# Expert blocks with the up weights copied to a fixed buffer and held stationary

## What was changed

VectorE gets a new step, `weights`: it reads the block's expert, and copies that expert's up weights (512, 768 or 512 columns) from `wmoe` into one of two halves of a fixed buffer, `w_up`. In *up* the weights in this buffer are now the stationary operand, 128 columns at a time, and the transposed rows are the moving one, so that the result comes out with the hidden features on the partitions: 4, 6 and 4 fp32 matmuls of 128 columns each. *turn* and its banks are gone, and the up results have three pairs of banks. In A VectorE adds the bias while it takes the result out of PSUM, and ScalarE does the Gelu as one activation of 512 columns, SBUF to SBUF. In B and C VectorE's product goes straight to `aT`, from which down takes it. *down* comes one iteration earlier.

```diff
             def up(n):
                 na, g, b = place(l, n)
-                expert[n] = e = pe.value_load(ebi[g][0:1, b:b + 1], min_val=0, max_val=NE - 1)
+                expert[n] = pe.value_load(ebi[g][0:1, b:b + 1], min_val=0, max_val=NE - 1)
                 pe.wait_ge(m["blockT_taken"], na + 1)
-                if na >= 2:
-                    pe.wait_ge(m["up_taken"], na - 1)
-                x = xTs[:, na % 3, :]
-                if l == 1:
-                    w = wmoe[:, bass.ds(e * (6 * P), 6 * P)].rearrange("p (c g n) -> p g c n", g=2, n=P)
-                    for i in range(2):
-                        mm = pe.matmul(UP[2 * (na % 2) + i][:, 0:3 * P], x, w[:, i, :, :], start=True, stop=True)
-                else:
-                    mm = pe.matmul(UP[2 * (na % 2)][:, :], x, wmoe[:, bass.ds(e * (4 * P), 4 * P)],
-                                   start=True, stop=True)
+                pe.wait_ge(m["up_weights"], na + 1)
+                if na >= 3:
+                    pe.wait_ge(m["act"], na - 2)
+                U = UP[na % 3]
+                for ch in range(H):
+                    for half in range(1 if l == 0 else 2):
+                        w = w_up[:, na % 2, (ch if l == 0 else 2 * ch + half) * P:]
+                        mm = pe.matmul(U[half][:, ch * P:(ch + 1) * P], w[:, 0:P], xTs[:, na % 3, :],
+                                       start=True, stop=True)
                 mm.then_inc(m["up"], 1)
...
-            for it in range(-2, N + 2):
+            for it in range(-2, N + 1):
                 if it + 2 < N:
                     take(it + 2)
                 if 0 <= it + 1 < N:
                     up(it + 1)
-                if 0 <= it - 2:
-                    down(it - 2)
-                if 0 <= it < N:
-                    turn(it)
+                if 0 <= it - 1:
+                    down(it - 1)
...
             def take(n):
                 a.wait_ge(m["blockT"], na + 1)
+                if na >= 3:
+                    a.wait_ge(m["up"], na - 2)
                 a.activation(xTs[:, na % 3, :], XT[:, 0:P], ACT.Copy).then_inc(m["blockT_taken"], 1)
...
             def act(n):
+                a.wait_ge(m["up_taken"], na + 1)
+                if na >= 3:
+                    a.wait_ge(m["down"], na - 2)
+                a.activation(aT[:, na % 3, :], us[:, na % 2, :], ACT.Gelu_apprx_tanh).then_inc(m["act"], 1)
...
+            def weights(n):
+                na, g, b = place(l, n)
+                if b == 0:
+                    dve.wait_ge(prepared, NG * l + g + 1)
+                expert[n] = dve.value_load(ebi[g][0:1, b:b + 1], min_val=0, max_val=NE - 1)
+                if na >= 2:
+                    dve.wait_ge(m["up"], na - 1)
+                dve.tensor_copy(w_up[:, na % 2, 0:wide], wmoe[:, bass.ds(expert[n] * wide, wide)])\
+                   .then_inc(m["up_weights"], 1)
...
                 if l == 0:
                     dve.wait_ge(m["up"], na + 1)
-                    i = dve.tensor_copy(us[:, na % 2, :], U[:, :])
+                    if na >= 2:
+                        dve.wait_ge(m["act"], na - 1)
+                    bias = vsb[:, bass.ds(expert[n] * 4 + vplace["b1"][0], 4)].unsqueeze(2).to_broadcast([P, 4, P])
+                    dve.tensor_tensor(us[:, na % 2, :].rearrange("p (c n) -> p c n", n=P),
+                                      U[0][:, :].rearrange("p (c n) -> p c n", n=P), bias, ALU.add)\
+                       .then_inc(m["up_taken"], 1)
                 else:
                     dve.wait_ge(m["gated"], na + 1 - NG * NBLK[0])
+                    dve.wait_ge(m["down"], na - 2)
+                    dve.tensor_tensor(aT[:, na % 3, 0:H * P], sg[:, na % 2, 0:H * P], U[1][:, 0:H * P], ALU.mult)\
+                       .then_inc(m["act"], 1)
...
-            for it in range(-1, N + 2):
-                if it + 1 < N:
+            for it in range(-2, N + 1):
+                if it + 2 < N:
+                    weights(it + 2)
+                if 0 <= it + 1 < N:
                     product(it + 1)
-                if 0 <= it - 2:
-                    down(it - 2)
+                if 0 <= it - 1:
+                    down(it - 1)
```

More of the change, by code:

```diff
@@ L89 @@
                  "skip_added", "route_done", "moe_scaled", "moe_ready", "moeT"]
-MOE_SIGNALS = ["blockT", "blockT_taken", "up", "gated", "up_taken", "hiddenT", "act", "down", "down_taken"]
+MOE_SIGNALS = ["blockT", "blockT_taken", "up_weights", "up", "gated", "up_taken", "act", "down", "down_taken"]
 def build(nc, fin, iin, consts, vecs, weights, out):
@@ L200, in build @@
         xTs = sb("xTs", [P, 3, P])
-        XT, YB, AT, UP = banks[0], banks[1], banks[2:4], banks[4:8]
+        XT, YB = banks[0], banks[1]
+        UP = [banks[2 + 2 * i:4 + 2 * i] for i in range(3)]
         class Stream:
@@ L249, in build @@
         b2rep = streams[0].squares
+        w_up = streams[1].qx[:, :, :, :, :].rearrange("p a b c q -> p (a b c q)")[:, 0:12 * P]\
+            .rearrange("p (a n) -> p a n", a=2)
         dma_const = sem("dma_const")
@@ L1572, in gate @@
                 a.wait_ge(m["up"], na + 1)
[L1573 to L1580, removed]
+                a.wait_ge(m["act"], na - 1)
+                a.activation(sg[:, na % 2, 0:H * P], UP[na % 3][0][:, 0:H * P], ACT.Silu).then_inc(m["gated"], 1)
             def act(n):
                 na, g, b = place(l, n)
[L1584 to L1596, removed]
+                a.wait_ge(m["up_taken"], na + 1)
+                if na >= 3:
+                    a.wait_ge(m["down"], na - 2)
+                a.activation(aT[:, na % 3, :], us[:, na % 2, :], ACT.Gelu_apprx_tanh).then_inc(m["act"], 1)
             for it in range(-2, N):
@@ L1600, in moe_act @@
                     take(it + 2)
[L1601 to L1604, removed]
+                if 0 <= it + 1 < N:
+                    if l == 0:
+                        act(it + 1)
+                    else:
+                        gate(it + 1)
         def moe_dve(l):
@@ L1608, in moe_dve @@
             N, H = NG * NBLK[l], CHUNKS[l]
+            wide = (4, 6, 4)[l] * P
+            expert = {}
+            def weights(n):
[7 more added lines that the diff above has]
+                   .then_inc(m["up_weights"], 1)
@@ L1610, in product @@
             def product(n):
                 na, g, b = place(l, n)
-                U = UP[2 * (na % 2)]
+                U = UP[na % 3]
                 if l == 0:
                     dve.wait_ge(m["up"], na + 1)
-                    i = dve.tensor_copy(us[:, na % 2, :], U[:, :])
+                    if na >= 2:
[4 more added lines that the diff above has]
+                       .then_inc(m["up_taken"], 1)
@@ L1616, in product @@
                 else:
                     dve.wait_ge(m["gated"], na + 1 - NG * NBLK[0])
[L1618 to L1624, removed]
@@ L1625, in product @@
-                i.then_inc(m["up_taken"], 1)
+                    dve.wait_ge(m["down"], na - 2)
+                    dve.tensor_tensor(aT[:, na % 3, 0:H * P], sg[:, na % 2, 0:H * P], U[1][:, 0:H * P], ALU.mult)\
+                       .then_inc(m["act"], 1)
             def down(n):
                 na, g, b = place(l, n)
[L1629 to L1632, removed]
+                e = expert.pop(n)
@@ L1640, in down @@
                 i.then_inc(m["down_taken"], 1)
+            dve.wait_ge(dma_w["moe"], 32 * (l + 1))
             if l == 0:
                 dve.wait_ge(dma_w["b2"], 16 * NE)
-            for it in range(-1, N + 2):
-                if it + 1 < N:
+            for it in range(-2, N + 1):
+                if it + 2 < N:
+                    weights(it + 2)
+                if 0 <= it + 1 < N:
                     product(it + 1)
-                if 0 <= it - 2:
-                    down(it - 2)
+                if 0 <= it - 1:
+                    down(it - 1)
         def moe_sp(l, behind=None):
```

## The computation

```
x = x + tanh(g_xattn[i]) * xattn_i(layernorm(x), ctx)
x = x + tanh(g_ffn[i])   * ffn_i(layernorm(x))
```

```
layer 1:  h = gelu(t @ w1[e] + b1[e]) @ w2[e] + b2[e]        128 -> 512 -> 128
layer 2:  h = (silu(t @ wg[e]) * (t @ wu[e])) @ wd[e]        128 -> 2 x 384 -> 128
layer 3:  h = (a * silu(g)) @ down[e],  (a, g) = t @ up[e]   128 -> 2 x 256 -> 128
out = sum over the chosen experts of weight * h
```

## Baseline

| | |
|---|---|
| Timed runs, median of 3 | 1410.59 us |
| Profiled execution, first to last instruction | 1411.3 us |
| TensorE matmuls / weight loads busy | 1225.6 us (87%) / 934.4 us (66%) |
| VectorE / ScalarE / GpSimd busy | 614.8 us (44%) / 513.9 us (36%) / 337.2 us (24%) |
| Mean granted TensorE clock | 0.835 of full speed |
| Stage A, about | 400 to 521 us |
| Stage B, about | 1013 to 1131 us |
| Stage C, about | 1329 to 1391 us |

### One profiled run, no edit

The page is one execution under the profiler, slowest core; times in us unless marked ns, Lnnn a source line. Parts: engine busy times, 40 slices in busy tenths (PEclk is TensorE's granted clock), DMA queues, the critical chain, the costliest instruction groups (busy, mean ns, idle before and its releaser), DMA issues. The chain is left out here.

```text
span 1411.3 us, 24787 instructions
## 1 busy us (share of the span) xinstructions
PE 1225.6 (87%) x9592; PEld 934.4 (66%) x9592; DVE 614.8 (44%) x1438; ACT 513.9 (36%) x1219; POOL 337.2 (24%) x312
## 2 busy tenths in 40 slices
PE   5898889888879998888897888988799989899894
PEld 4566666666657778777566777856577756766662
DVE  3434544445434336463444556454333334344332
ACT  3332434335335552323241232333244443244251
POOL 1011025020240514411203421220422361230412
PEclk9688778898779997879777788977699987778797
DMA  9000000000051231000000000000022130000022
GB/s 340 4 1 1 2 1 29 18 1 1 1 163 58 80 119 66 12 1 1 0 2 3 23 21 1 0 1 1 18 67 77 54 120 5 1 31 1 26 81 68
DMA packets 54033, 52.93 MB, mean 38 GB/s; under 512 B 6816, under 2 KB 49312, under 8 KB 53024
## 3 DMA queue, kind: packets, MB, share of 16 engines
q1 hardware_dynamic: 48800, 40.85, 8.9%
q0 software_dynamic: 5120, 10.50, 2.5%
HBM read 34.02 MB, written 17.30 MB: 36 GB/s over the span
## 5 line engine op out<-in xcount | busy, mean ns | idle before, releaser
L361 POOL TENSOR_TENSOR small<-small,neghalf 128x4 f32<-128x4 f32 x56 | 56.7, 1020 | 612.9 <-DVE small L383 414.9
L639 DVE TENSOR_REDUCE mx<-bank 128x8 f32<-128x512 f32 x128 | 88.1, 688 | 170.8 <-PE bank L478 144.4
L568 ACT ACTIVATE probsT<-bank 128x512 f32<-128x512 f32 x128 | 73.9, 597 | 195.3 <-PE bank L490 195.3
L1537 PEld LDWEIGHTS bank<-wmoe,otx 128*128 128x128 f32 x764 | 103.1, 191 | 51.7 <-issue 40.2
L1226 POOL DMA_INDIRECT yg<-ybuf,posi x80 | 77.1, 963 | 218.8 <-DMA ybuf<-otx 191.7
L501 PEld LDWEIGHTS bank<-vblk,probsT 128*64 128x64 f32 x2048 | 86.5, 165 | 51.3 <-issue 32.6
L501 PE MATMUL bank<-vblk,probsT 128*64 128x18 f32 x2048 | 98.5, 233 | 18.4 <-DVE upd L627 16.3
L490 PE MATMUL bank<-csb,probs 128*128 128x128 f32 x512 | 102.1, 345 | 13.3 <-ACT probs L572 13.3
L1537 PE MATMUL bank<-wmoe,otx 128*128 x764 | 105.9, 276 | 4.2 <-DVE otx L1639 1.8
L286 PE MATMUL bank<-warm_x,warm_w 128*128 128x224 bf16 x540 | 104.5, 300 | 0.0
L490 PEld LDWEIGHTS bank<-csb,probs 128*128 128x128 f32 x512 | 75.1, 177 | 40.3 <-issue 20.9
(11 more groups left out here) (271 smaller groups left out, 2184.6 us busy)
## 6 DMA issues: line engine op xcount, KB each, us to landing
ybuf<-otx SPq DMA_DIRECT2D x122, 64.0 KB
xblk<-xbuf SPq DMA_DIRECT2D x26, 256.0 KB
wmoe<-in_w_moe SPq DMA_DIRECT2D x3, 2048.0 KB, 10.1
wmoe<-in_w_moe SPq DMA_DIRECT2D x1, 3072.0 KB, 10.4
xbuf<-otx SPq DMA_DIRECT2D x2, 1472.0 KB, 19.9
wmoe<-in_w_moe SPq DMA_DIRECT2D x1, 1536.0 KB, 13.8
xbuf<-rows,posi POOLq DMA_INDIRECT x80, 2.2
yg<-ybuf,posi POOLq DMA_INDIRECT x80
```

Source lines behind the costliest of these rows:

```text
L639: link(c, dve.tensor_reduce(s.mx[:, k % 2, :], s3, AX.X, ALU.max))
L1537: mm = pe.matmul(YB[:, 0:P], aT[:, na % 3, ch * P:(ch + 1) * P], wmoe[:, bass.ds(e * (H * P) + at, P)], start=(ch == 0), stop=(ch == H - 1))
```

## Expected

TensorE's own order of work, or a loop of waits through it, sets the pace. From 1411.3: A -19.4, B -10.3, C -2.6, first downs -3, GpSimd +1, together -34.3, gave 1377 us; range 1360 to 1392, forecast's own 1369 to 1385.

## Measured

Run time went down by 2.7%.

The changed kernel takes 1366.9 us (median of 1367.6, 1360.0, 1366.2 and 1379.8) against 1410.5 us before, a ratio of 0.9731 with a 95% interval of 0.9672 to 0.9791. The profiled execution of after was timed at 1367.6 us, and its span is 1365.8.

A forecast was written before the change was run, and what follows sets the result against it.

The forecast's parts named there:

- the price of a pair: TensorE in all three stages: one weight load and matmul of 128 columns, 0.111 us from one to the next.
- rival 3: Up's loads on TensorE not hidden under matmuls, 0.19 us a pair: 1447 us; chance 0.05 together with the low clock.
- the read is what A and C lost: TensorE's read of the expert's number ahead of up, 0.85 us partly hidden, costing 0.1 to 0.2 us a block before.
- streaming sums: TensorE's pair times added per block: 2.29, 2.41, 1.62 us before in A, B, C; 1.89, 2.11, 1.44 after.
- The loop through VectorE's eviction, down's wait, the read and up: C: waits from up through gate and product to the up two blocks later, 3.5 us for two blocks, 1.75 each.
- A's loop: A: waits from down's end through the expert read, weights copy, product and up, 5.90 us for three blocks, 1.97 each.
- the loop's 2.16: B: waits through up, gate, product, eviction and read, 4.31 us for two blocks, just over streaming's 2.11.
- the 1 us: A and B: GpSimd's weighings and sums delay a few of VectorE's weights copies, adding 1 us in all.
- the end: Last two downs of each stage, waiting on the one YB bank: 1.84 us a step in A, 1.3 in C.
- rival 1: All three stages: the reads hide and streaming alone sets the pace, giving 1362 us; chance 0.12.
- If the time between the stages moves by more than 2 us: Sign of a wrong forecast: the work outside the three stages was to go on as now.
- If up waits for VectorE's copy: Sign of a wrong forecast: TensorE's up held by the weights copy, put at 0.49 us, or 0.7 in B.

The follow-up runs named there:

- the second profile: A new profile of the changed kernel, unaltered, from a repeat that took 1375.0 us in the median, ratio 0.9758 to the kernel before.
- The last kernel: Changed kernel with TensorE's expert read moved behind up's matmuls and the weights copies on ScalarE in A and B, VectorE in C: 1355.0 us, ratio 0.9674.

## Review

### Why the prediction was right, and where it wasn't

**Right: what bounds the kernel, and the price of a pair.** Time went with the pairs that TensorE streams. Putting back only those (4, 3 and 2 a block) gives 28.9 of 29.7 us back. Up's pairs stand 0.111 us apart, as the earlier trace rows had them for down. The wide matmul that they replace costs 0.43 there, so four narrow ones equal one wide one in fp32, and rival 3, dearer pairs, is out. By an estimate from the figures of the Trainium skill ("TensorE: Matmul & The Clock Gate", section "Back-to-back issue gap") four narrow ones would have cost 2.5 wide ones. These rows don't agree, and they decide.

**Right: the read is what A and C lost.** With the read out of the way the kernel before runs at 2.30, 2.40 and 1.63, the prediction's streaming sums to 0.01. The prediction said that it goes on costing something after the change, and so it does: 0.12 to 0.14 us a block in A, 0.17 in C.

**Right in size: C.** The loop through VectorE's eviction, down's wait, the read and up was put at 1.75 us; C's steps are 1.73 in the mean without the last two. Taking the read out of that loop took 4.9 us off C, of the 6 expected. That the other pieces of the loop set the rest of the pace was not tested.

**Wrong: A's loop.** The step that failed is "the copy is in the loop", with its sum of 5.90 / 3 = 1.97. A second copy in front of it added nothing to A's typical step, so the copy has at least 0.43 us of slack there. That 1.97 lies near the 2.02 that A takes without the weighing is chance. What stands in its place is simpler: the read ahead of up, covered only as far as pairs are still queued, every other block or so 0.2 us late. I had that price (0.85 us) and the place, and added a loop to it.

**Near, but not by its mechanism: B.** B's typical step is streaming's 2.12 and not the loop's 2.16. Every few blocks one takes 2.2 to 2.4, and the mean away from the weighing and the last steps is 2.17. With the read behind up all these are 2.12.

**Too small for one execution: GpSimd.** Priced at 1 us; in the first profile the two long steps cost 1.8 in A (3.88 against 2.05) and 1.1 in B (3.18 against 2.12), 2.9 together. In the second profile one step of 3.10 in A cost 1.1 and B had none. So the 1 us fits the second execution and not the first. The nearest row showed a stretch from 0.49 to 1.52, beside a GpSimd operation of 1.26; the weighing takes 1.91, and I didn't scale by that.

**Where the sum was off.** A is off by 4.3 us: 1.9 for the step beside the weighing (3.88 against 1.97), and 42 x 0.056 = 2.4 for the others (2.026 in the mean). B is off by 2.4: 1.0 for the weighing, 41 x 0.014 = 0.6 for the step, and 0.8 for the end. There I counted 43 steps at full length, but before's last steps were short already while the pipeline emptied (2.29 and 2.06 in B ahead of the last two), and after's last but one is 1.84, not 1.52.

**Luck: the total.** 1366.9 lies nearer to rival 1 (1362) than to 1377, and outside the forecast's own range of 1369 to 1385, yet rival 1 is not what happened: the stages gave 29.7 us, less than the 34.3 forecast and far less than rival 1's 49. They alone would make about 1380 of 1410.5; the rest of the way goes, as far as shown, with the clock in the unchanged rounds.

**Two of the signs of being wrong came up.** "If the time between the stages moves by more than 2 us": it moved by 16 and says nothing of the change, since it moves by 8 between two profiles of one kernel. The test was too tight: I had taken three timed runs within 0.3 us for the kernel's scatter, and later runs of before lie between 1381.7 and 1412.4. "If up waits for VectorE's copy": it did, once in A (1.87 us) and once in B (1.03), both times beside the weighing. The price of that was in the sum, under GpSimd, so the sign could not tell the forecast from a wrong one.

**Smaller ones.** The copy took 0.43 us against the 0.49 assumed, and 0.56 for 768 columns against 0.7. From the start of VectorE's eviction to the copy it took 0.76 against 0.8. The first downs came 3.6 us earlier instead of 3. In rival 3 the +77 for a low clock in A is counted from the forecast, 43 x (3.77 - 1.97); from the kernel before, as the terms beside it are, it would be 43 x 3.77 + 3.7 - 107.8 = +58.

### What to carry to other kernels

Where TensorE streams without a gap, count its weight-and-matmul pairs by the distance between their starts: removing four pairs of 0.11 us was worth 0.4 us a block, and relieving ScalarE at the same time was worth little. A register read in TensorE's queue is work too; put it behind matmuls that are already queued, not ahead of the next ones' waits. And before giving VectorE an SBUF-to-SBUF copy that TensorE waits for, look at what GpSimd does in that stage: a ScalarE copy that is 0.2 us longer was the faster one in A and B, and the slower one in C, where GpSimd weighs nothing.

### What the hardware showed that I had not expected

- Only some VectorE instructions are held by GpSimd. Beside weighings of 1.91 us the copies took 2.13 and 2.82 us instead of 0.43, while VectorE's product, which reads PSUM, and ScalarE's copy of the same weights kept their times. The last kernel's timeline:

```profile
470.12 0.63 ACT L1573 ACTIVATE qx<-wmoe 128x512 f32 x1
470.16 1.91 POOL L1241 TENSOR_TENSOR yg<-yg,wts 128x1024 f32<-128x1024 f32 x1
...
470.49 0.69 DVE L1624 TENSOR_TENSOR otx<-bank,vsb 128x512 f32<-128x512 f32 x1 [0.71 <-PE bank L1526]
```

  The Trainium skill, "SBUF — State Buffer", section "SBUF: two separate sides", names which ones take the shared pair of ports: a VectorE instruction in a two-port mode or with two SBUF inputs, against one of GpSimd, for the whole instruction. These rows agree, the product's 0.69 among them. On who is held the section goes by which of the two starts first. The records don't agree with that: the copy of 2.82 us starts 0.62 ahead of the weighing, longer than a copy takes, and was held all the same. Why is open.
- In the kernel with two copies the granted clock fell inside a stage, from the 2.4 to the 1.2 GHz level and back, once in A and once in B. Before it fell TensorE's loads had stood still for 2.43 us in A and for 3.11 us in B. Around the stalls of 1.87 us in after and 2.04 in the kernel with the read behind up it stayed at 1.00. That the stalls brought it down is likely by these rows, but not shown. The stall of 2.04:

```profile
478.31 0.97 PEld L1526 LDWEIGHTS bank<-xTs,qx 128*128 128x128 f32 x8 [2.04 <-issue]
```

- Of the 1100 us in the unchanged rounds, 409 to 450 were at 1.2 GHz, differently in each execution. A profile's stage times, taken where the clock is 1.00, are then a far finer measure (within 1 us) than the median of the runs (some 10 us of scatter).
